# Tiles of four rows per partition in three slots, dots a tile ahead, all large transfers from one queue

## Chip, cores and metric

One core of one Trainium2 chip runs the kernel. The metric is the device time of one execution in microseconds (us), the median of three runs.

## The reference

`initial` and `X` are 16384 x 2048 in float32, `alphas` is 2048 x 1, `bias` has 2048 elements:

```python
scale = X @ alphas
return initial * scale + X + bias
```

Each row of X is reduced with alphas to one number, which scales the same row of initial; X and bias are added. 134.2 MB are read twice (X, initial) and 134.2 MB are written.

## The kernel before

A tile is 256 rows: 128 partitions with ROWS = 2 consecutive rows each, so that a partition's share of one transfer is 4096 contiguous elements (16 KB). There are 64 tiles of three large transfers, 2 MB each: X into `x_tiles`, initial into `init_tiles`, and the result, which takes the place of initial in `init_tiles`, out to memory. Both buffers have SLOTS = 4 slots; tile n lies in slot n mod 4.

At the start ScalarE's queue loads alphas and bias as one row each (L200, L201). TensorE spreads them over 128 partitions with a row of ones, into PSUM (`alphas_all` L122, `bias_all` L127), where they stay.

All work on the tiles is VectorE's, in this order for one tile: `dots` (L135, per row of a partition one multiply with a running sum, and a small instruction that reads the sum into `scales`), `shifts` (L142, X + bias in place), `mixes` (L151, initial x scale + shifted X, into `init_tiles`). Dots wait for the X of the tile, mixes for its initial and for the dots and shifts of the row.

Two queues issue the large transfers. SyncE's (SP) issues the loads: after the first four tiles, for tile n first X (L91), which waits until the mixes of tile n - 4 are done, then initial (L94), which waits until the store of tile n - 4 has landed. ScalarE's (ACT) issues the store of each tile as soon as its mixes are done (L196). The last tile's initial is loaded, mixed and stored in four half rows (L111, L162, L210; 4 KB per partition), each with a wait of its own.

The queues issue in program order; loops run with `Fori` over passes of four tiles, and the first and last tiles are written out.

Of the kernel before, what the change touches and what calls it, by code (L numbers as in the profile page):

```python
# [7 lines left out]
PARTITIONS = 128  # L24
ROWS = 2
SLOTS = 4
BANK = 512
PIECES = 2
# [3 lines left out]
def rec_scale_program(nc, initial, X, alphas, bias, out):  # L32
    B, D = X.shape
# [3 lines left out]
    assert B % TILE_ROWS == 0 and D % BANK == 0 and D % PIECES == 0 and TILES % SLOTS == 0  # L37
    assert 2 * BANKS <= 8
    PASSES = TILES // SLOTS

    with ExitStack() as ctx:  # L41
# [11 lines left out]
        alphas_row = sbuf("alphas_row", [1, D])  # L53
        bias_row = sbuf("bias_row", [1, D])
        alphas_all = ctx.enter_context(nc.psum_tensor("alphas_all", [PARTITIONS, D], F32))
        bias_all = ctx.enter_context(nc.psum_tensor("bias_all", [PARTITIONS, D], F32))

# [5 lines left out]
        last_init_loaded = [sem(f"last_init_loaded{i}") for i in range(ROWS * PIECES)]  # L63
        last_stored = sem("last_stored")
        last_mixes_done = sem("last_mixes_done")
        stored = [sem(f"stored{s}") for s in range(SLOTS)]
        dots_done = sem("dots_done")
        shifts_done = sem("shifts_done")
        mixes_done = sem("mixes_done")

        def tile_of(dram, row0):

            return dram[bass.ds(row0, TILE_ROWS), :].rearrange("(p r) d -> p r d", p=PARTITIONS)

        LAST = SLOTS - 1
        LAST_ROW0 = (TILES - 1) * TILE_ROWS
        PIECE = D // PIECES

        def piece(c):
            return slice(c * PIECE, (c + 1) * PIECE)  # L80

        block = ctx.enter_context(nc.Block())

        @block.sync
        def _(sp):
            def load_again(n, s):

                row0 = n * (SLOTS * TILE_ROWS) + s * TILE_ROWS

                sp.wait_ge(mixes_done, n * (SLOTS * ROWS) + (s + 1 - SLOTS) * ROWS)  # L90
                sp.dma_start(x_tiles[:, s], tile_of(X, row0)).then_inc(x_loaded[s], DMA_DONE)  # L91

                sp.wait_ge(stored[s], n * DMA_DONE)
                sp.dma_start(init_tiles[:, s], tile_of(initial, row0)).then_inc(init_loaded[s], DMA_DONE)  # L94


            for s in range(SLOTS):
                sp.dma_start(x_tiles[:, s], tile_of(X, s * TILE_ROWS)).then_inc(x_loaded[s], DMA_DONE)
                sp.dma_start(init_tiles[:, s], tile_of(initial, s * TILE_ROWS)).then_inc(init_loaded[s], DMA_DONE)
            with sp.Fori(1, PASSES - 1) as n:  # L100
                for s in range(SLOTS):
                    load_again(n, s)
            for s in range(SLOTS - 1):
                load_again(PASSES - 1, s)

            sp.wait_ge(mixes_done, (TILES - SLOTS) * ROWS)
            sp.dma_start(x_tiles[:, LAST], tile_of(X, LAST_ROW0)).then_inc(x_loaded[LAST], DMA_DONE)
            sp.wait_ge(stored[LAST], (PASSES - 1) * DMA_DONE)
            for r in range(ROWS):
                for c in range(PIECES):  # L110
                    sp.dma_start(init_tiles[:, LAST, r, piece(c)],  # L111
                                 tile_of(initial, LAST_ROW0)[:, r, piece(c)]).then_inc(
                                     last_init_loaded[r * PIECES + c], DMA_DONE)


        @block.tensor
        def _(pe):
            pe.wait_ge(ones_ready, 1)
            pe.wait_ge(alphas_loaded, DMA_DONE)
            for b in range(BANKS):  # L120
                cols = slice(b * BANK, (b + 1) * BANK)
                nc.tensor.matmul(alphas_all[:, cols], ones[:], alphas_row[:, cols],  # L122
                                 start=True, stop=True).then_inc(alphas_spread, 1)
            pe.wait_ge(bias_loaded, DMA_DONE)
            for b in range(BANKS):
                cols = slice(b * BANK, (b + 1) * BANK)
                nc.tensor.matmul(bias_all[:, cols], ones[:], bias_row[:, cols],  # L127
                                 start=True, stop=True).then_inc(bias_spread, 1)

        @block.vector  # L130
        def _(dve):
            def dots(n, s):
                dve.wait_ge(x_loaded[s], n * DMA_DONE + DMA_DONE)
                for r in range(ROWS):
                    nc.vector.tensor_tensor_reduce(  # L135
                        out=products[:, r], in0=x_tiles[:, s, r], in1=alphas_all[:], scale=1.0,
                        scalar=0.0, op0=ALU.mult, op1=ALU.add,
                        accum_out=scales[:, s, r:r + 1]).then_inc(dots_done, 1)

            def shifts(s):  # L140
                for r in range(ROWS):
                    nc.vector.tensor_tensor(x_tiles[:, s, r], x_tiles[:, s, r], bias_all[:],  # L142
                                            ALU.add).then_inc(shifts_done, 1)

            def mixes(n, s):
                dve.wait_ge(init_loaded[s], n * DMA_DONE + DMA_DONE)
                for r in range(ROWS):
                    slices = n * (SLOTS * ROWS) + (s * ROWS + r + 1)
                    dve.wait_ge(dots_done, slices)
# [34 lines left out]
            for s in range(SLOTS):  # L184
                dots(PASSES - 1, s)
                shifts(s)
                if s < LAST:
                    mixes(PASSES - 1, s)
# [53 lines left out]
```

## Time and profile before

| | |
|---|---|
| time, median of 3 runs | 943.84 us (943.83 to 944.17) |
| span of the profiled execution | 942.2 us; its own time is not listed apart from the three runs, the median is 1.6 us above the span |
| VectorE (DVE) busy | 859.3 us, 91% of the span |
| TensorE matmul (PE) busy | 14.0 us, all at the start |
| ScalarE, SyncE | no computation, they issue transfers |
| moved by DMA | 402.69 MB in 28517 packets, mean 427 GB/s over the span |
| DMA queue of SyncE / of ScalarE | 268.44 MB / 134.24 MB |

Read it with the 40 slices of the span in mind: a digit is the busy share of an engine in tenths, the GB/s row gives what all 16 DMA engines of the core moved in a slice of 23.6 us. A line number is one of the kernel before. "Idle before" is the time in which an engine stood ahead of a group of instructions, and what ended it. "To landing" is the time from the issue of a transfer until its last semaphore increment. SPq and ACTq are the queues of SyncE and ScalarE. The timeline merges instructions of one kind that follow each other (x2), and instructions on VectorE overlap by less than a tenth of a microsecond.

### The profile page before, as it was taken

To read this page: it belongs to the slowest core of one execution; us is meant where nothing else is said; L and a number is where in the kernel's file an instruction comes from. 1 tells how busy PE (TensorE), PEld (TensorE's weight loads), DVE (VectorE), ACT (ScalarE), POOL (GpSimd) and SP (SyncE) were. 2 spreads that over 40 slices of the span, in tenths; PEclk is the share of its full clock that TensorE was granted. 3 is DMA by queue.
4 is the path that set the end of the run, shared out by engine and by line. 5 is a ranking of instruction groups with operands and counts; after the bars stand their busy time and mean duration, and the time that the engine had idled before them with its cause. 6 is when DMAs were issued, how large, how long until landed. Compare 5 with 4: busy or idle time off the path is not lost. (4 is left out here: it accounts for less than half of the span.)

```text
span 942.2 us, 1529 instructions
## 1 busy us (share of the span) xinstructions
PE 14.0 (1%) x16; PEld 5.2 (1%) x16; DVE 859.3 (91%) x515; POOL 0.2 (0%) x4
## 2 busy tenths in 40 slices
PE   5000000000000000000000000000000000000000
PEld 2000000000000000000000000000000000000000
DVE  4999999989989998899999988989889898898997
POOL 0000000000000000000000000000000000000000
DMA  9999999999999999999999999999999999999998
GB/s 383 425 429 432 433 430 431 431 434 429 431 431 434 427 433 431 431 430 431 433 430 431 431 431 431 429 433 430 431 431 432 430 431 432 430 432 431 431 431 344
DMA packets 28517, 402.69 MB, mean 427 GB/s; under 512 B 3170, under 2 KB 3170, under 8 KB 4194
## 3 DMA queue, kind: packets, MB, share of 16 engines
q1 hardware_dynamic: 18864, 268.44, 66.8%
q10 hardware_dynamic: 9652, 134.24, 33.3%
q14 instruction: 1, 0.01, 0.0%
HBM read 268.45 MB, written 134.22 MB: 427 GB/s over the span
## 5 line engine op out<-in xcount | busy, mean ns | idle before, releaser
L135 DVE CUSTOM_DVE_ANT_0 products<-x_tiles,alphas_all 128x2048 f32<-128x2048 f32 x128 | 287.6, 2284 | 76.3 <-DMA x_tiles<-in_r_X_dram 66.6
L151 DVE SCALAR_TENSOR_TENSOR init_tiles<-init_tiles,scales,x_tiles 128x2048 f32<-128x2048 f32 x126 | 290.2, 2343 | 0.0
L142 DVE TENSOR_TENSOR x_tiles<-x_tiles,bias_all 128x2048 f32<-128x2048 f32 x128 | 286.6, 2280 | 2.3 <-PE bias_all L127 2.3
L135 DVE DVE_READ_ACCUMULATOR2_ANT scales<- 128x1 f32 x128 | 10.5, 82 | 0.0
L122 PE MATMUL alphas_all<-alphas_row,ones 1*128 1x512 f32 x8 | 7.2, 1072 | 3.5 <-DMA alphas_row<-in_L_rec_alphas_dram 3.5
L127 PE MATMUL bias_all<-bias_row,ones 1*128 1x512 f32 x8 | 7.0, 1056 | 0.0
L162 DVE SCALAR_TENSOR_TENSOR init_tiles<-init_tiles,scales,x_tiles 128x1024 f32<-128x1024 f32 x4 | 4.9, 1279 | 0.1
L127 PEld LDWEIGHTS bias_all<-bias_row,ones 1*128 1x128 f32 x8 | 2.7, 333 | 4.2 <-issue 4.2
L122 PEld LDWEIGHTS alphas_all<-alphas_row,ones 1*128 1x128 f32 x8 | 2.5, 327 | 6.6 <-issue 6.6
L167 DVE MEMSET ones<- 1x128 f32 x1 | 0.2, 165 | 0.8 <-PEq L229 0.8
L229 POOL MEMSET const-bfloat16-1.0<- 128x1 bf16 x1 | 0.1, 102 | 0.0
L229 POOL MEMSET const-uint8-127<- 128x1 uint8 x1 | 0.1, 101 | 0.0
L229 POOL MEMSET const-float32-0.0<- 128x1 f32 x1 | 0.1, 99 | 0.2 <-issue 0.2
L229 POOL MEMSET const-float32-1.0<- 128x1 f32 x1 | 0.1, 98 | 0.0
## 6 DMA issues: line engine op xcount, KB each, us to landing
x_tiles<-in_r_X_dram SPq DMA_DIRECT2D x64, 2048.0 KB, 44.8
init_tiles<-in_r_initial_dram SPq DMA_DIRECT2D x63, 2048.0 KB, 38.4
out_dram<-init_tiles ACTq DMA_DIRECT2D x63, 2048.0 KB, 13.7
init_tiles<-in_r_initial_dram SPq DMA_DIRECT2D x4, 512.0 KB, 35.9
out_dram<-init_tiles ACTq DMA_DIRECT2D x4, 512.0 KB, 2.8
alphas_row<-in_L_rec_alphas_dram ACTq DMA_DIRECT2D x1, 8.0 KB
bias_row<-in_L_rec_bias_dram ACTq DMA_DIRECT2D x1, 8.0 KB
```

Source lines behind the costliest of these rows:

```text
L122: nc.tensor.matmul(alphas_all[:, cols], ones[:], alphas_row[:, cols], start=True, stop=True).then_inc(alphas_spread, 1)
L127: nc.tensor.matmul(bias_all[:, cols], ones[:], bias_row[:, cols], start=True, stop=True).then_inc(bias_spread, 1)
L135: nc.vector.tensor_tensor_reduce(out=products[:, r], in0=x_tiles[:, s, r], in1=alphas_all[:], scale=1.0, scalar=0.0, op0=ALU.mult, op1=ALU ...
L142: nc.vector.tensor_tensor(x_tiles[:, s, r], x_tiles[:, s, r], bias_all[:], ALU.add).then_inc(shifts_done, 1)
L151: nc.vector.scalar_tensor_tensor(out=init_tiles[:, s, r], in0=init_tiles[:, s, r], scalar=scales[:, s, r:r + 1], in1=x_tiles[:, s, r], op0 ...
L162: nc.vector.scalar_tensor_tensor(out=init_tiles[:, LAST, r, piece(c)], in0=init_tiles[:, LAST, r, piece(c)], scalar=scales[:, LAST, r:r + ...
L167: nc.vector.memset(ones[:], 1.0).then_inc(ones_ready, 1)
L229: nc = _bacc.Bacc("TRN2", target_bir_lowering=False, num_devices=1)
```

## The change

- A tile is 512 rows, ROWS = 4 (32 KB per partition and transfer, 4 MB per transfer), 32 tiles, SLOTS = 3. `products` keeps one row instead of two, and the rows of alphas and bias are staged inside the last slot of `init_tiles`, so that initial of tile 2 waits for `bias_spread`.
- alphas and bias are loaded as 16 parts of 128 elements, each part padded by 4 elements.
- SyncE issues all large transfers, the stores too. For tile n: store n when its mixes are done, X of tile n + 3 into the same slot, a wait for store n to land, initial of tile n + 3. ScalarE's queue has the two small loads alone.
- VectorE runs the dots and shifts of tile n + 1 ahead of the mixes of tile n, dot and shift of a row in turn. Every dot waits for the dot before it (one row of `products`).
- At the end X of the last tile is issued ahead of initial of the tile before it; the last tile is handled in three whole rows and two half rows.

The diff, cut to its core:

```diff
-ROWS = 2
-SLOTS = 4
+ROWS = 4
+SLOTS = 3
...
-        products = sbuf("products", [PARTITIONS, ROWS, D])
+        products = sbuf("products", [PARTITIONS, D])
...
+    PIECES = [(r, 0, D) for r in range(ROWS - 1)] + [(ROWS - 1, 0, D // 2), (ROWS - 1, D // 2, D // 2)]
+        staging = init_tiles[0:1, SLOTS - 1].rearrange("p r d -> p (r d)")
...
         def _(sp):
-            def load_again(n, s):
-                row0 = n * (SLOTS * TILE_ROWS) + s * TILE_ROWS
-                sp.wait_ge(mixes_done, n * (SLOTS * ROWS) + (s + 1 - SLOTS) * ROWS)
-                sp.dma_start(x_tiles[:, s], tile_of(X, row0)).then_inc(x_loaded[s], DMA_DONE)
-                sp.wait_ge(stored[s], n * DMA_DONE)
-                sp.dma_start(init_tiles[:, s], tile_of(initial, row0)).then_inc(init_loaded[s], DMA_DONE)
+            def store(k, n, s):
+                sp.wait_ge(mixes_done, k * (SLOTS * ROWS) + (s + 1) * ROWS)
+                sp.dma_start(tile_of(out, n), init_tiles[:, s]).then_inc(stored[s], DMA_DONE)
+            load_x(0, 0)
+            load_init(0, 0)
+            load_x(1, 1)
+            for s in range(2, SLOTS):
+                load_x(s, s)
+                load_init(s - 1, s - 1)
+            sp.wait_ge(bias_spread, BANKS)
+            load_init(SLOTS - 1, SLOTS - 1)
+            LOADS = PREV // SLOTS
+            with sp.Fori(0, LOADS - 1) as k:
+                for s in range(SLOTS):
+                    store(k, k * SLOTS + s, s)
+                    load_x(k * SLOTS + (s + SLOTS), s)
+                    sp.wait_ge(stored[s], k * DMA_DONE + DMA_DONE)
+                    load_init(k * SLOTS + (s + SLOTS), s)
+            for n in range((LOADS - 1) * SLOTS, PREV):
+                s, after = n % SLOTS, n + SLOTS
+                store(n // SLOTS, n, s)
+                if after < TILES:
+                    load_x(after, s)
...
+                if after == LAST:
+                    sp.wait_ge(stored[PREV_SLOT], PREV // SLOTS * DMA_DONE)
+                    load_init(PREV, PREV_SLOT)
+                    sp.wait_ge(stored[LAST_SLOT], LAST // SLOTS * DMA_DONE)
+                    for i, (r, c, w) in enumerate(PIECES):
+                        sp.dma_start(init_tiles[:, LAST_SLOT, r, c:c + w],
+                                     tile_of(initial, LAST)[:, r, c:c + w]).then_inc(last_init_loaded[i], DMA_DONE)
+            store(PREV // SLOTS, PREV, PREV_SLOT)
+            for i, (r, c, w) in enumerate(PIECES):
+                sp.wait_ge(last_mixes_done, i + 1)
+                sp.dma_start(tile_of(out, LAST)[:, r, c:c + w],
+                             init_tiles[:, LAST_SLOT, r, c:c + w]).then_inc(last_stored, DMA_DONE)
...
         def _(dve):
+            def dots_and_shifts(k, s):
+                dve.wait_ge(x_loaded[s], k * DMA_DONE + DMA_DONE)
+                for r in range(ROWS):
+                    dot(k * SLOTS + s, s, r)
+                    shift(s, r)
...
+            dots_and_shifts(0, 1)
+            PERIODS = PREV // SLOTS
+            with dve.Fori(0, PERIODS) as k:
+                for s in range(1, SLOTS - 1):
+                    dots_and_shifts(k, s + 1)
+                    mixes(k, s)
+                dots_and_shifts(k + 1, 0)
+                mixes(k, SLOTS - 1)
+                dots_and_shifts(k + 1, 1)
+                mixes(k + 1, 0)
...
         def _(act):
-            def store(n, s):
-                act.wait_ge(mixes_done, n * (SLOTS * ROWS) + (s + 1) * ROWS)
-                act.dma_start(tile_of(out, n * (SLOTS * TILE_ROWS) + s * TILE_ROWS),
-                              init_tiles[:, s]).then_inc(stored[s], DMA_DONE)
```

Three places of the order, first SyncE's queue in its loop. Before, one tile (the queue's waits stand in brackets; REGISTER_ALU and ISA rows without a tile compute addresses and counts):

```order
L91 ISA [waits mixes_done]
L91 DMA x_tiles<-in_r_X_dram 128x4096
L93 REGISTER_ALU
L94 DMA init_tiles<-in_r_initial_dram 128x4096 [waits stored0]
L90 REGISTER_ALU
```

And now, one tile of the same loop (out_dram is the result):

```order
L96 ISA [waits mixes_done]
L96 DMA out_dram<-init_tiles 128x8192
L88 ISA
L88 DMA x_tiles<-in_r_X_dram 128x8192
L113 ISA
L91 DMA init_tiles<-in_r_initial_dram 128x8192 [waits stored0]
L95 REGISTER_ALU
```

The store has moved from ScalarE's queue to the head of the tile's group in this one, the group is for tiles twice as large, and the wait on stored0 is for the store issued two transfers earlier.

Second, the end of SyncE's queue in the changed kernel, from the store of tile 27 on (after these rows stand only the stores of the last tile's pieces):

```order
L96 DMA out_dram<-init_tiles 128x8192 [waits mixes_done]
L88 DMA x_tiles<-in_r_X_dram 128x8192
L96 DMA out_dram<-init_tiles 128x8192 [waits mixes_done]
L88 DMA x_tiles<-in_r_X_dram 128x8192
L91 DMA init_tiles<-in_r_initial_dram 128x8192 [waits stored0]
L130 DMA init_tiles<-in_r_initial_dram 128x2048 [waits stored1]
L130 DMA init_tiles<-in_r_initial_dram 128x2048 x2
L130 DMA init_tiles<-in_r_initial_dram 128x1024 x2
L96 DMA out_dram<-init_tiles 128x8192 [waits mixes_done] x2
```

In order: store 27, X 30, store 28, X 31, initial 30, initial 31 in pieces, stores 29 and 30. X 31 has moved ahead of initial 30.

Third, VectorE in its loop. Before, one tile:

```order
L135 ISA products,scales<-x_tiles,alphas_all 128x2048 [waits x_loaded0]
L135 ISA scales 128x1
L135 ISA products,scales<-x_tiles,alphas_all 128x2048
L135 ISA scales 128x1
L142 TENSOR_TENSOR x_tiles<-x_tiles,bias_all 128x2048 x2
L149 ISA [waits init_loaded0]
L151 SCALAR_TENSOR_TENSOR init_tiles<-init_tiles,scales,x_tiles 128x2048 [waits shifts_done,dots_done]
```

Now the last of four rows' dots and shifts of tile n + 1, the mixes of tile n, and the wait at which tile n + 2 begins:

```order
L159 ISA products,scales<-x_tiles,alphas_all 128x2048 [waits dots_done]
L159 ISA scales 128x1
L165 TENSOR_TENSOR x_tiles<-x_tiles,bias_all 128x2048
L176 ISA
L180 SCALAR_TENSOR_TENSOR init_tiles<-init_tiles,scales,x_tiles 128x2048 [waits init_loaded1,shifts_done,dots_done]
L180 SCALAR_TENSOR_TENSOR init_tiles<-init_tiles,scales,x_tiles 128x2048 x3
L170 ISA
L158 ISA [waits x_loaded0]
```

The mixes stand a tile behind the dots, with one set of waits for four rows, and the shift follows its own dot.

## Rows read from the trace of the kernel before

**Rows 1.** The page: span, busy time, slices of DMA share and GB/s, packets.

```profile
span 942.2 us, 1529 instructions
...
PE 14.0 (1%) x16; PEld 5.2 (1%) x16; DVE 859.3 (91%) x515; POOL 0.2 (0%) x4
...
DMA  9999999999999999999999999999999999999998
GB/s 383 425 429 432 433 430 431 431 434 429 431 431 434 427 433 431 431 430 431 433 430 431 431 431 431 429 433 430 431 431 432 430 431 432 430 432 431 431 431 344
DMA packets 28517, 402.69 MB, mean 427 GB/s; under 512 B 3170, under 2 KB 3170, under 8 KB 4194
```

**Rows 2.** Windows: stretch, length, busy us of four engines, clock, DMA share, GB/s.

```profile
100.00:500.00 400.00, 0.00 (x0) 0.00 (x0) 369.01 (x219) 0.00 (x0) 1.00 1.01 431
500.00:900.00 400.00, 0.00 (x0) 0.00 (x0) 366.85 (x219) 0.00 (x0) 1.00 1.01 431
```

**Rows 3.** Waits: engine and line, releaser: us in total, times, longest.

```profile
DVE products L135 <- DMA x_tiles<-in_r_X_dram: 66.6, 57, 1.2
```

**Rows 4.** Timeline, VectorE, 26 to 122 us: start, length, what.

```profile
26.44 2.28 DVE L135 CUSTOM_DVE_ANT_0 products<-x_tiles,alphas_all 128x2048 f32<-128x2048 f32 x1
...
53.11 2.28 DVE L135 CUSTOM_DVE_ANT_0 products<-x_tiles,alphas_all 128x2048 f32<-128x2048 f32 x1
...
121.39 2.29 DVE L135 CUSTOM_DVE_ANT_0 products<-x_tiles,alphas_all 128x2048 f32<-128x2048 f32 x1 [1.17 <-DMA x_tiles<-in_r_X_dram]
```

**Rows 5.** Timeline, the last tile: start, length, what, idle before.

```profile
924.91 2.29 DVE L135 CUSTOM_DVE_ANT_0 products<-x_tiles,alphas_all 128x2048 f32<-128x2048 f32 x1 [1.24 <-DMA x_tiles<-in_r_X_dram]
...
933.90 4.87 DVE L162 SCALAR_TENSOR_TENSOR init_tiles<-init_tiles,scales,x_tiles 128x1024 f32<-128x1024 f32 x4
935.22 3.92 ACTq L210 DMA_DIRECT2D out_dram<-init_tiles  x4
```

**Rows 6.** The page, large DMA issues: count, KB each, median us to landing.

```profile
x_tiles<-in_r_X_dram SPq DMA_DIRECT2D x64, 2048.0 KB, 44.8
init_tiles<-in_r_initial_dram SPq DMA_DIRECT2D x63, 2048.0 KB, 38.4
out_dram<-init_tiles ACTq DMA_DIRECT2D x63, 2048.0 KB, 13.7
```

**Rows 7.** Windows of the first microseconds.

```profile
1.00:2.00 1.00, 0.00 (x0) 0.00 (x0) 0.00 (x0) 0.00 (x0) 1.00 1.23 221
2.00:3.00 1.00, 0.00 (x0) 0.00 (x0) 0.00 (x0) 0.00 (x0) 1.00 0.43 82
```

**Rows 8.** Windows of the hole at the end.

```profile
932.00:933.00 1.00, 0.00 (x0) 0.00 (x0) 1.00 (x1) 0.00 (x0) 1.00 0.65 274
933.00:934.00 1.00, 0.00 (x0) 0.00 (x0) 0.91 (x2) 0.00 (x0) 1.00 0.13 53
...
935.00:936.00 1.00, 0.00 (x0) 0.00 (x0) 1.00 (x2) 0.00 (x0) 1.00 0.00 0
```

**Rows 9.** Windows of the last stores, in 4 KB packets.

```profile
936.00:941.00 5.00, 0.00 (x0) 0.00 (x0) 2.77 (x3) 0.00 (x0) 1.00 1.00 403
...
938.00:939.00 1.00, 0.00 (x0) 0.00 (x0) 0.78 (x1) 0.00 (x0) 1.00 1.04 414
```

**Rows 10.** The last stores: ns to issue, us to landing.

```profile
L210 ACTq DMA_DIRECT2D out_dram<-init_tiles x4: 338/338/339, 935.2 to 938.8; - x4
...
DMA to landing us min/median/max: 2.6/2.8/2.9
```

**Rows 11.** Waits of SyncE's own queue.

```profile
SPq L94 <- DMA out_dram<-init_tiles: 777.6, 59, 14.0
```

**Rows 12.** Timeline of the start: first dot, first shift, first stores.

```profile
10.68 2.29 DVE L135 CUSTOM_DVE_ANT_0 products<-x_tiles,alphas_all 128x2048 f32<-128x2048 f32 x1 [9.69 <-PE alphas_all L122]
...
17.51 4.48 DVE L142 TENSOR_TENSOR x_tiles<-x_tiles,bias_all 128x2048 f32<-128x2048 f32 x2 [2.32 <-PE bias_all L127]
...
26.69 27.00 ACTq L196 DMA_DIRECT2D out_dram<-init_tiles  x3
```

More of the change, by code:

```diff
@@ L69, in rec_scale_program, with tile_of, bank_of_row @@
         mixes_done = sem("mixes_done")
[L71 to L80, printed above, removed]
+        last_mixes_done = sem("last_mixes_done")
+        def tile_of(dram, n):
+            return dram[bass.ds(n * TILE_ROWS, TILE_ROWS), :].rearrange("(p r) d -> p r d", p=PARTITIONS)
+        def bank_of_row(row, b):
+            parts = BANK // PART
+            return row[:, b * parts:(b + 1) * parts, :]
         block = ctx.enter_context(nc.Block())
@@ L100, in _, with load_x @@
[L100 to L113, printed above, removed]
+            def load_x(n, s):
+                sp.dma_start(x_tiles[:, s], tile_of(X, n)).then_inc(x_loaded[s], DMA_DONE)
@@ L131, in _, with dot, shift, mixes @@
         def _(dve):
-            def dots(n, s):
-                dve.wait_ge(x_loaded[s], n * DMA_DONE + DMA_DONE)
-                for r in range(ROWS):
[L135 to L140, printed above, removed]
-                for r in range(ROWS):
[L142 to L149, printed above, removed]
-                    dve.wait_ge(shifts_done, slices)
+            def dot(n, s, r):
+                if not isinstance(n, int) or n or r:
+                    dve.wait_ge(dots_done, n * ROWS + r)
+                nc.vector.tensor_tensor_reduce(
+                    out=products[:], in0=x_tiles[:, s, r], in1=alphas_all[:], scale=1.0,
+                    scalar=0.0, op0=ALU.mult, op1=ALU.add,
+                    accum_out=scales[:, s, r:r + 1]).then_inc(dots_done, 1)
+            def shift(s, r):
+                nc.vector.tensor_tensor(x_tiles[:, s, r], x_tiles[:, s, r], bias_all[:],
+                                        ALU.add).then_inc(shifts_done, 1)
+            def dots_and_shifts(k, s):
+                dve.wait_ge(x_loaded[s], k * DMA_DONE + DMA_DONE)
+                for r in range(ROWS):
+                    dot(k * SLOTS + s, s, r)
+                    shift(s, r)
+            def mixes(k, s):
+                dve.wait_ge(dots_done, (k * SLOTS + s) * ROWS + ROWS)
+                dve.wait_ge(shifts_done, (k * SLOTS + s) * ROWS + ROWS)
+                dve.wait_ge(init_loaded[s], k * DMA_DONE + DMA_DONE)
+                for r in range(ROWS):
                     nc.vector.scalar_tensor_tensor(
@@ L167, in _ @@
             nc.vector.memset(ones[:], 1.0).then_inc(ones_ready, 1)
             dve.wait_ge(alphas_spread, BANKS)
-            dots(0, 0)
+            dve.wait_ge(x_loaded[0], DMA_DONE)
+            for r in range(ROWS):
+                dot(0, 0, r)
             dve.wait_ge(bias_spread, BANKS)
-            shifts(0)
+            for r in range(ROWS):
+                shift(0, r)
             mixes(0, 0)
-            for s in range(1, SLOTS):
-                dots(0, s)
-                shifts(s)
-                mixes(0, s)
@@ L178, in _ @@
-            with dve.Fori(1, PASSES - 1) as n:
-                for s in range(SLOTS):
-                    dots(n, s)
-                    shifts(s)
-                    mixes(n, s)
[L184 to L188, printed above, removed]
+            dots_and_shifts(0, 1)
[8 more added lines that the diff above has]
+                mixes(k + 1, 0)
@@ L189, in _ @@
+            for n in range(PERIODS * SLOTS + 1, LAST):
+                dots_and_shifts((n + 1) // SLOTS, (n + 1) % SLOTS)
+                mixes(n // SLOTS, n % SLOTS)
             mix_last()
@@ L192, in _, with parts_of @@
         def _(act):
[L193 to L215 removed]
+            def parts_of(vector):
+                return vector.rearrange("p (a d) -> p a d", a=SPRAY)
+            act.dma_start(alphas_row, parts_of(alphas.rearrange("d a -> a d"))).then_inc(alphas_loaded, DMA_DONE)
+            act.dma_start(bias_row, parts_of(bias.rearrange("(a d) -> a d", a=1))).then_inc(bias_loaded, DMA_DONE)
 _INS = ['r_initial', 'r_X', 'L0_rec_alphas', 'L0_rec_bias']
```

63 lines of the change are left out of this document (27 added, 36 removed).

## The prediction

> **What bounds the kernel now.** I read the page first. VectorE is busy 91% of the span, the DMA row shows 9 in every slice but the last, and the GB/s row stays between 425 and 434 from the second slice to the last but one [rows 1]. Two stretches of 400 us both give 431 GB/s at a DMA share of 1.01 [rows 2]. So the DMA engines set the pace and VectorE is close behind. The waits agree: the dots wait for X 57 times, never more than 1.2 us, 66.6 us in all [rows 3]; no mix waits.
>
> The timeline gives both rates. While VectorE still works off its late start, the dot of tile 1 starts at 26.44 and that of tile 3 at 53.11 [rows 4]: four rows per partition cost it **26.67 us** (per row 2.2 for the dot, 2.2 for the shift, 2.27 for the mix). Later, with the wait in it, the first dot of tile 8 starts at 121.39 and that of tile 63 at 924.91 [rows 4, 5]: 55 tiles in 803.5 us, 14.61 us each. A tile is three transfers of 2,048 KB [rows 6], so one takes **4.870 us** and a 4 MB one would take 9.740 us. 189 transfers (all but store 62 and the last tile's init and store) lie up to the dot at 924.91, so the start costs 924.91 - 189 x 4.870 = **4.5 us**, as the slow second window suggests [rows 7].
>
> The end: X of the last tile lands at 924.9, its two dots and shifts take 9 us, and the DMA engines run empty meanwhile: 274 GB/s in 932 to 933, then 53, and 0 in 935 to 936 [rows 8]. The first half-row mix ends near 935.2, its store is issued at 935.22 [rows 5], and bytes flow from 936, 0.8 us after. That hole is some 3 us, then come 2 MB of stores in 4 KB packets and about 1 us to the end of the span. The span is 942.2 us against a median of 943.84, so 1.6 us lie around it.
>
> **The change, part by part.** No byte and no arithmetic instruction is removed: 128 dots, 128 shifts and 128 rows of mixes stay. What moves is the following.
>
> 1. *Larger packets.* A partition's share of a transfer grows from 16 KB to 32 KB. Per DMA engine the 24 packets of three 2 MB transfers become 12 for the same bytes. What does a packet cost beside its bytes? At 431 GB/s an engine takes 16384 x 16 / 431 = 608 ns for 16 KB [rows 2]. The 4 KB packets of the last stores ran at 414 GB/s in the best microseconds and at 403 over five [rows 9], 158 and 163 ns each. With time = a + bytes x b, a is (4 x 158 - 608) / 3 = 8 ns, or 14 ns from the mean. The other end is 0, if size has no part in it. Those last stores are also fed piece by piece behind 1.2 us mixes, which depresses them, so I lie below the better row and nearer to it than to 0: **a = 6 ns**. A gain of more than 14 ns nothing supports; below 0 would need long packets to be slower, which no row suggests.
> The Trainium skill ("DMA: Bandwidth & Descriptors", "Why small descriptors are slow") gives about 3 fixed cycles per packet, which at the 850 MHz of that page's section "Where 436 GB/s comes from" is an estimated 3.5 ns; by it the time below would be 945.2 instead of 943.4. No single row here shows the cycles.
>
> 2. *The tail, where four-row tiles cost.* In the new order of the queue, X 30 is the 89th transfer (31 X, 30 init, 28 stores). From before's rate it lands at 4.5 + 89 x 9.740 = 871.3; the 712 long packets save 712 x 6 ns = 4.3 us: **867.1**. VectorE waits for it, since a tile takes 26.7 of 29.1 us. After it VectorE must do dots and shifts 30, mixes 29, dots and shifts 31, mixes 30: two whole tiles, 53.3 us, and only then can store 30 be issued: 920.4. The DMA engines meanwhile have store 28, X 31, init 30, init 31 and store 29, 5 x 9.69 = 48.5 us, and run empty at 915.6. First bytes of store 30 come 0.8 us after the last mix: 921.2. So the hole of 3 us becomes one of about **5.6 us**. Store 30 lasts to 930.9. The pieces of tile 31 are mixed in 9.2 us (three rows at 2.27, two halves at 1.2), inside store 30, so their stores follow without a gap: 9.9 us for 4 MB in 8 KB and 4 KB packets. Last bytes 940.8, end of the span 941.8, time **943.4**. Before, only 2 MB were left after the hole; now it is 8 MB. X 31 lands 19.4 us after X 30 and is needed after 26.7; init 30 is needed after 44.3 and lands after 29; both hidden.
>
> 3. *One queue.* SP now issues the stores, 0.34 us each [rows 10]; ACT's issues go. Queued behind store n on SP are X n+3 (same condition, so no later) and the wait for store n to land ahead of init n+3. Before, SP stood at that wait for 777.6 us [rows 11] and it cost nothing, since the queue was deep: X took 44.8 us to land [rows 6]. Now, from the landing of X n+2 (call it 0): init n+2 until 9.7, store n until 19.4, X n+3 until 29.1. Store n lands some 0.7 us or more after its bytes (a 0.5 MB piece takes 2.6 to 2.9 us, of which 1.2 are bytes and 0.8 issue [rows 10]), init n+3 is issued by 21 to 23 and has 6 us of cover; store n+1 is issued at 26.7 + 0.4 with init n+3 ahead of it until 38.8. Cost nothing. If the cover went, each tile would wait in full.
>
> 4. *The start.* Dots of tile 0 wait for 4 MB: start near 14.2 instead of 10.68 [rows 12]; store 0 is issued at 41 instead of 26.69. The six first transfers keep the DMA engines busy to 4.5 + 58.4 = 63. Init 2 waits for the bias in PSUM, there at 17.5 [rows 12], with 48 us of transfers ahead. Store 1 comes at 85, queue until 92: the tightest point, 7 us. By tile 4 VectorE waits for X again. Cost nothing. Alphas and bias spread over more engines reach a place where nobody waits for them.
>
> 5. *Dots and shifts alternate, a tile ahead.* Same durations and count. Each dot waits for the previous dot, a shift ago, and mixes wait for results a tile old: nothing. In tile 0 four dots follow each other: at most 0.1 us each, in cover. It is the running ahead that puts mixes 29 between dots 30 and 31 in part 2.
>
> The sum against before's own span of 942.2: with a = 0 the chain of part 2 ends at 946.0, +3.8 for the tail; the packets take back 4.2; 941.8, no change.
>
> **Rivals.**
> *R1, packets cost more:* with a = 10 ns, the time is 943.4 - 0.712 x 4 = 940.6; with 14 ns, 937.7. It becomes faster by over 0.2% from a = 8 ns on. For it the mean of 403, against it that this mean holds gaps.
> *R2, the change of packet size doesn't happen or gives nothing:* 32 KB runs cut into 16 KB, or the 608 ns being all bytes. a = 0: 947.6, slower. It is slower by over 0.2% below a = 2.7 ns. For it: that 431 GB/s may be a plain limit; against it the drop at 4 KB.
> *R3, the single queue stops where a store ends:* before, a store shared the engines with loads of another queue, which could fill any stop. Now X n+3 stands behind it. At 0.7 us for each of 28 stores the time is 963; it decides from 0.08 us per store on. Against it: four stores in a row kept a share of 1.00 in 936 to 941 [rows 9]. The Trainium skill (same page, "Anatomy of one DMA") has a semaphore update wait until the last byte is confirmed, which it makes most of 2 us; whether the ring behind it waits too no run here shows, and if it did by 2 us per store the time would be near 1000.
>
> **Numbers.** Forecast 0.50, R1 0.24, R2 0.19, R3 0.07. A measurement of this kernel can tell about 0.2% (1.9 us) from no change. Forecast is "same"; R1 is faster; R2 and R3 slower. Range 940.4 (a = 10 ns) to 948.0 (a = 0 and a little of R3).
>
> **What would show it.** DMA packets near 15,000 instead of 28,517 [rows 1] (32 KB kept whole), and 432.5 to 433.5 GB/s in 100 to 900; 431 is R2, 434 or more is R1, less than 430 is R3. Waits for X of about 2.4 us per tile. DMA at 0 GB/s for 5 to 6 us around 915 to 921, and VectorE without a gap for the 53 us before. If VectorE waits for init, or the GB/s row dips mid-kernel, part 3 is wrong; if the first dot starts after 16 us, part 4.

## The result, and the profile after

The changed kernel takes **946.8 us** (median of 7 runs, 945.99 to 947.77) against 943.92 (7 runs, 943.83 to 944.17): ratio 1.0029, 95% interval 1.0018 to 1.0039. It is slower by 2.9 us. The forecast was 943.4 with a range up to 948.0: the time lies in the range, but "same" was the likeliest case and the measured one is "slower". The ratios in this document are taken from a kernel's fast runs alone (within 1.5% of its fastest), the medians from all of its runs, so that in e3, e7 and e10, whose runs scatter more, the median gives the larger loss.

The page of the changed kernel, the lines that answer to [rows 1] and [rows 6]:

```profile
span 945.0 us, 1102 instructions
...
PE 14.0 (1%) x16; PEld 5.1 (1%) x16; DVE 856.7 (91%) x514; POOL 0.2 (0%) x4
...
GB/s 400 422 422 440 424 440 426 437 427 440 427 437 429 436 430 436 430 434 430 436 430 437 429 437 427 437 430 437 427 438 426 440 427 438 426 438 387 423 355 355
DMA packets 15041, 402.68 MB, mean 426 GB/s; under 512 B 1696, under 2 KB 1728, under 8 KB 2240
...
x_tiles<-in_r_X_dram SPq DMA_DIRECT2D x32, 4096.0 KB, 30.6
init_tiles<-in_r_initial_dram SPq DMA_DIRECT2D x31, 4096.0 KB, 19.4
out_dram<-init_tiles SPq DMA_DIRECT2D x31, 4096.0 KB, 21.4
```

15041 packets: the 32 KB runs are kept whole. The GB/s row swings between 422 and 440 since a slice of 23.6 us now holds two or three transfers of 9.7 us; three of the last four slices are lower than before. Windows of the changed kernel (columns as in [rows 2]), the middle and the hole:

```profile
100.00:500.00 400.00, 0.00 (x0) 0.00 (x0) 369.98 (x222) 0.00 (x0) 1.00 1.00 433
500.00:860.00 360.00, 0.00 (x0) 0.00 (x0) 331.89 (x200) 0.00 (x0) 1.00 1.00 433
...
918.00:919.00 1.00, 0.00 (x0) 0.00 (x0) 1.00 (x2) 0.00 (x0) 1.00 0.01 0
...
920.00:924.00 4.00, 0.00 (x0) 0.00 (x0) 4.00 (x3) 0.00 (x0) 1.00 0.00 0
924.00:925.00 1.00, 0.00 (x0) 0.00 (x0) 1.00 (x1) 0.00 (x0) 1.00 1.22 524
```

433 GB/s, as forecast (432.5 to 433.5), and 6 us without a byte, 918 to 924, where before there were 3 [rows 8]. The wait of the dots and the end in the timeline, in the columns of [rows 3] and [rows 5]:

```profile
DVE products L159 <- DMA x_tiles<-in_r_X_dram: 60.4, 26, 2.8
```

```profile
869.89 2.29 DVE L159 CUSTOM_DVE_ANT_0 products<-x_tiles,alphas_all 128x2048 f32<-128x2048 f32 x1 [2.27 <-DMA x_tiles<-in_r_X_dram]
...
887.52 9.13 DVE L180 SCALAR_TENSOR_TENSOR init_tiles<-init_tiles,scales,x_tiles 128x2048 f32<-128x2048 f32 x4
...
914.20 9.13 DVE L180 SCALAR_TENSOR_TENSOR init_tiles<-init_tiles,scales,x_tiles 128x2048 f32<-128x2048 f32 x4
923.25 9.26 DVE L190 SCALAR_TENSOR_TENSOR init_tiles<-init_tiles,scales,x_tiles 128x2048 f32<-128x2048 f32 x5
925.62 7.44 SPq L135 DMA_DIRECT2D out_dram<-init_tiles  x5
```

869.89 is the first dot of tile 30. From there VectorE has no gap until 923.25, where the mixes of tile 30 end: 53.36 us, forecast 53.3. But it starts at 869.9, not at the forecast's 867.1. That is 2.8 of the 3.4 us between forecast and result; 0.3 lie behind the mixes (923.25 to the end of the span is 21.7, forecast 21.4), 0.2 around the span (946.8 - 945.0 = 1.8, forecast 1.6).

Why is X 30 late, at a mean rate as forecast? A transfer has landed when the last of the 16 DMA engines has incremented its semaphore. From the packet and semaphore records of the trace, by kernel: how many large packets of 100 to 860 us took over 60 ns longer than their median (the counts move by up to 4 with the exact edges of the stretch), by how much in all, and how far apart the first and the last of the 16 increments of an X transfer are (first tile, near 500 us, last before 875 us):

```
before           packets of 16384 B, over 60 ns late in 100 to 860 us:     0, sum    0.0 us; X spread first 0.8, near 500 us 1.2, last before 875 us 1.6
after            packets of 32768 B, over 60 ns late in 100 to 860 us:    31, sum    7.0 us; X spread first 0.7, near 500 us 3.4, last before 875 us 3.8
e2_halves        packets of 16384 B, over 60 ns late in 100 to 860 us:    22, sum    4.6 us; X spread first 0.8, near 500 us 2.9, last before 875 us 3.3
e4_in_order      packets of 32768 B, over 60 ns late in 100 to 860 us:    36, sum    7.9 us; X spread first 1.1, near 500 us 4.4, last before 875 us 5.2
e9_all_loads     packets of 32768 B, over 60 ns late in 100 to 860 us:     0, sum    0.0 us; X spread first 1.2, near 500 us 1.6, last before 875 us 1.7
e1_two_queues    packets of 32768 B, over 60 ns late in 100 to 860 us:   491, sum  225.5 us; X spread first 1.0, near 500 us 5.6, last before 875 us 9.7
e7_queue_alone   packets of 16384 B, over 60 ns late in 100 to 860 us:  1599, sum  686.5 us; X spread first 1.2, near 500 us 2.6, last before 875 us 3.3
e12_more_turns   packets of 16384 B, over 60 ns late in 100 to 860 us:  1412, sum  576.5 us; X spread first 0.5, near 500 us 3.5, last before 875 us 3.6
e6_size_alone    packets of 32768 B, over 60 ns late in 100 to 860 us:    64, sum   11.2 us; X spread first 1.0, near 500 us 3.9, last before 875 us 5.3
e8_ahead_alone   packets of 16384 B, over 60 ns late in 100 to 860 us:     0, sum    0.0 us; X spread first 1.1, near 500 us 1.4, last before 875 us 1.4
```

In the changed kernel the spread grows to 3.8 us; before, that of X stayed near 1.6 (that of initial, for which no mix waited, reached 3.5). Measured from the mean of the 16, which is what a mean rate gives, the last increment of X 30 comes 3.0 us late (869.7 against 866.8); before, that of X 63 came 1.3 us late (924.9 against 923.6). The 31 late packets add up to 7.0 us, 0.4 us per engine, too little to show in the rate, but they fall on few engines: from one landing to the next the lag of the last engines rises at initial loads alone, each just ahead of a store in the queue. Following the packets of each DMA engine from 150 to 860 us (one starts where the one before ends), 13 engines need 1211.3 to 1212.1 ns for 32 KB with what lies around it, two 1213.1, and one 1214.8; before, all need 608.2 to 608.5 ns for 16 KB.

### The profile page after: what moved, and what is told of

The parts are those of the page before. It is cut to its first block and busy times, and to the rows that moved or that the text cites. A ratio compares the mean times of both kernels' runs of the same rounds, so it can differ in the third digit from the quotient of the medians.

```text
span 945.0 us, 1102 instructions
## 1 busy us (share of the span) xinstructions
PE 14.0 (1%) x16; PEld 5.1 (1%) x16; DVE 856.7 (91%) x514; POOL 0.2 (0%) x4
## 2 busy tenths in 40 slices
DMA packets 15041, 402.68 MB, mean 426 GB/s; under 512 B 1696, under 2 KB 1728, under 8 KB 2240
## 5 line engine op out<-in xcount | busy, mean ns | idle before, releaser
L159 DVE CUSTOM_DVE_ANT_0 products<-x_tiles,alphas_all 128x2048 f32<-128x2048 f32 x128 | 292.0, 2281 | 74.9 <-DMA x_tiles<-in_r_X_dram 60.4
L165 DVE TENSOR_TENSOR x_tiles<-x_tiles,bias_all 128x2048 f32<-128x2048 f32 x128 | 291.9, 2282 | 0.0
L180 DVE SCALAR_TENSOR_TENSOR init_tiles<-init_tiles,scales,x_tiles 128x2048 f32<-128x2048 f32 x124 | 283.1, 2345 | 0.1
L190 DVE SCALAR_TENSOR_TENSOR init_tiles<-init_tiles,scales,x_tiles 128x2048 f32<-128x2048 f32 (+1 forms) x5 | 9.3, 1916 | 0.0
L146 PE MATMUL alphas_all<-init_tiles,ones 1*128 1x512 f32 x8 | 7.2, 1072 | 8.2 <-DMA init_tiles<-in_L_rec_alphas_dram 8.2
L150 PE MATMUL bias_all<-init_tiles,ones 1*128 1x512 f32 x8 | 7.0, 1056 | 0.0
L150 PEld LDWEIGHTS bias_all<-init_tiles,ones 1*128 1x128 f32 x8 | 2.7, 332 | 4.2 <-issue 4.2
L146 PEld LDWEIGHTS alphas_all<-init_tiles,ones 1*128 1x128 f32 x8 | 2.5, 325 | 11.3 <-issue 11.3
## 6 DMA issues: line engine op xcount, KB each, us to landing
out_dram<-init_tiles SPq DMA_DIRECT2D x31, 4096.0 KB, 21.4
```

What stands on the lines that cost most here:

```text
L146: nc.tensor.matmul(alphas_all[:, b * BANK:(b + 1) * BANK], ones[:], bank_of_row(alphas_row, b), start=True, stop=True).then_inc(alphas_spr ...
L150: nc.tensor.matmul(bias_all[:, b * BANK:(b + 1) * BANK], ones[:], bank_of_row(bias_row, b), start=True, stop=True).then_inc(bias_spread, 1)
L159: nc.vector.tensor_tensor_reduce(out=products[:], in0=x_tiles[:, s, r], in1=alphas_all[:], scale=1.0, scalar=0.0, op0=ALU.mult, op1=ALU.ad ...
L180: nc.vector.scalar_tensor_tensor(out=init_tiles[:, s, r], in0=init_tiles[:, s, r], scalar=scales[:, s, r:r + 1], in1=x_tiles[:, s, r], op0 ...
L190: nc.vector.scalar_tensor_tensor(out=init_tiles[:, LAST_SLOT, r, c:c + w], in0=init_tiles[:, LAST_SLOT, r, c:c + w], scalar=scales[:, LAST ...
```

## The experiments

Each kernel is an edit of the changed kernel; the times are medians, and the kernel before, run beside them, took 943.9 to 944.0. The first four test the forecast's terms and the first theory, T1: on one queue some engines fall behind where a store follows a load.

### e1_two_queues

ScalarE's queue issues the stores again; SyncE's only waits for the mixes.

```diff
-                    store(k, k * SLOTS + s, s)
+                    mixed(k, s)
                     load_x(k * SLOTS + (s + SLOTS), s)
...
+            with act.Fori(0, ROUNDS) as k:
+                for s in range(SLOTS):
+                    store(k, k * SLOTS + s, s)
```

> The changed kernel with its stores issued by ScalarE's queue again; sizes, slots and the order on VectorE stay. Theory T1 (on one queue, some of the 16 DMA engines lose 0.1 to 0.4 us where a store follows a load, so that one engine ends up 3.8 us behind and X 30 lands late): the 16 increments of an X transfer spread over less than 2 us at the end instead of 3.8, X 30 lands at 867.6 to 868.2 instead of 869.9, time 944.3 to 945.0. Rival T2 (the lag comes with 32 KB packets, whatever the queue): spread 3.8 us, time 946.8 as the changed kernel. Both: the hole before store 30 stays at 5 to 6 us.

Measured: **969.2 us**, ratio 1.026 (1.023 to 1.028). Neither T1 nor T2 expected that. Its windows:

```profile
100.00:500.00 400.00, 0.00 (x0) 0.00 (x0) 364.02 (x217) 0.00 (x0) 1.00 1.00 428
500.00:860.00 360.00, 0.00 (x0) 0.00 (x0) 318.11 (x192) 0.00 (x0) 1.00 0.98 411
```

The rate falls as the kernel goes on, with a DMA share of 0.98 to 1.00: the 491 late packets cost 225.5 / 16 = 14 us per engine, and at a share of 0.98 the engines are also empty for some 7 us of the last 360. A second queue is no cure for the lag: with 4 MB tiles and dots a tile ahead it costs 22 us more than one.

### e2_halves

```diff
             def load_x(n, s):
-                sp.dma_start(x_tiles[:, s], tile_of(X, n))
+                for h in range(2):
+                    sp.dma_start(x_tiles[:, s, 2 * h:2 * h + 2], tile_of(X, n)[:, 2 * h:2 * h + 2])
```

and so for initial and stores.

> The changed kernel with each large transfer issued as two of 16 KB per partition, in the same order on the same queue. A packet costs 5.3 ns beside its bytes by the two traces (608.3 and 1211.3 ns), so X 30 lands 712 x 5.3 ns = 3.8 us later. T1 (lag made by turns from load to store, of which there are as many): 950.7. T2 (lag made by long packets): spread back to under 2 us, 948.6. Packet size worth nothing: 946.8.

Measured: **950.9 us**, ratio 1.0072 (1.0059 to 1.0085), with its spread at 3.3 us: T1's number; T2 falls, since 16 KB packets lag too. Windows:

```profile
100.00:500.00 400.00, 0.00 (x0) 0.00 (x0) 366.89 (x219) 0.00 (x0) 1.00 1.01 430
500.00:860.00 360.00, 0.00 (x0) 0.00 (x0) 330.03 (x199) 0.00 (x0) 1.00 1.01 430
```

430 instead of 433 GB/s. Its first dot of tile 30 starts at 873.90, 4.0 us later than the changed kernel's. So long packets are worth 4 us, about as forecast (4.3).

### e3_rows2_slots6

`ROWS = 2`, `SLOTS = 6`, and alphas and bias staged in two slots of initial.

> The changed kernel with ROWS 2 and SLOTS 6 (same bytes in flight, one queue, dots a tile ahead; bias staged one slot earlier). The tail after the last but one X is then 26.7 us on VectorE against eight transfers of 4.87 = 39 us: no hole. All transfers back to back: 4.5 + 192 x 4.867 = 939, + 1.0 + 1.8 = 941.8 without a lag. T1: twice as many turns, so a lag of 4 to 6 us: 945.5 to 948. T2: 16 KB packets, lag under 2 us: 942 to 943.5.

Measured: **1006.8 us**, ratio 1.049 (1.043 to 1.055), 983 to 1026 from run to run; the profiled run is one of 1016.0. No theory expected so much. From 150 us on many slices of its page stand between 357 and 403 GB/s. One queue with tiles of 2 MB per transfer is something else than one queue with 4 MB; the transfer's size alone is not it, as e2 has 2 MB transfers too, two of a kind in a row.

### e4_in_order

```diff
-            dots_and_shifts(0, 1)
-            PERIODS = PREV // SLOTS
-            with dve.Fori(0, PERIODS) as k:
...
+            PERIODS = LAST // SLOTS
+            with dve.Fori(1, PERIODS) as k:
+                for s in range(SLOTS):
+                    dots_and_shifts(k, s)
+                    mixes(k, s)
...
-                if after < PREV:
+                if after < LAST:
                     sp.wait_ge(stored[s], len(range(s, after, SLOTS)) * DMA_DONE)
                     load_init(after, s)
```

> The changed kernel with dots, shifts and mixes of one tile in turn, no tile ahead, and initial of tile 30 loaded ahead of store 28; 4 rows, 3 slots, one queue stay. If the hole is the price of two tiles on VectorE behind X 30, then behind X 31 stand only its dots and shifts and one row of mixes, 17.6 + 2.3 + 0.8 = 20.7 us, against initial 31 and stores 29 and 30, 29.1 us: no hole, 5.4 us less, 941.4 (T1 with the lag of 3.8 us kept in it). If the hole has another cause: 946.8 or more.

Measured: **940.9 us**, ratio 0.9959 (0.9946 to 0.9972): 5.9 us less than the changed kernel, and 3.0 less than the kernel before. Its timeline at the end, and the window in which the last tile is still being worked on:

```profile
900.63 2.29 DVE L156 CUSTOM_DVE_ANT_0 products<-x_tiles,alphas_all 128x2048 f32<-128x2048 f32 x1 [2.44 <-DMA x_tiles<-in_r_X_dram]
...
918.43 9.27 DVE L187 SCALAR_TENSOR_TENSOR init_tiles<-init_tiles,scales,x_tiles 128x2048 f32<-128x2048 f32 x5
920.81 7.25 SPq L132 DMA_DIRECT2D out_dram<-init_tiles  x5
```

```profile
915.00:920.00 5.00, 0.00 (x0) 0.00 (x0) 4.91 (x4) 0.00 (x0) 1.00 0.99 426
920.00:925.00 5.00, 0.00 (x0) 0.00 (x0) 5.00 (x3) 0.00 (x0) 1.00 0.93 398
```

From the landing of the last X it is 17.8 us to the first mix, and initial 31 and stores 29 and 30 are there to fill them: no hole. The lag now stands at the very end instead: the last 16 increments of the stores are spread over 5.2 us.

The two surprises asked for a theory of the stalls. T3: the rows read and written at a time meet in the memory, by their distance. T4: it depends on the traffic, not on addresses. The next four separate these, and take the parts of the change one by one.

### e5_two_queues_shifted

The kernel of e1, its stores of tiles 0 to 29 written three tiles further (the last three of them to tiles 0 to 2), so that the rows of the result are in other places.

```diff
-            with act.Fori(0, ROUNDS) as k:
+            with act.Fori(0, ROUNDS - 1) as k:
                 for s in range(SLOTS):
-                    store(k, k * SLOTS + s, s)
+                    store(k, k * SLOTS + s + SLOTS, s)
+            for s in range(SLOTS):
+                store(ROUNDS - 1, s, s)
```

> The kernel of e1_two_queues, with the stores of tiles 0 to 29 going to another place of the result: store n to tile n + 3, stores 27 to 29 to tiles 0 to 2 (the same bytes, packets, queues and waits; only the rows that are written at a time are others). T1 has fallen: with two queues single packets took up to 1.5 us longer than their 1.21 us, and the time was 969.2. Theory T3 (memory): a packet is held up when the rows read and the rows written at the same time meet in the memory, which depends on the distance between the two: the stalls change by far more than half, and the time is under 955 or over 985. Rival T4 (traffic: long packets of two queues beside each other, whatever their addresses): 964 to 973 as before.

Measured: **970.0 us**, ratio 1.0282 (1.0267 to 1.0297), against 969.2. Another distance, the same time: for the distance tried, T3 falls.

### e6_size_alone

The edits of e1 and e4 together: what is left of the change is tile size and slots, with the staging, the alternation of dots and shifts and the pieces of the last tile.

> The tile size and slots of the change alone: 4 rows, 3 slots, but stores on ScalarE's queue and dots, shifts, mixes of one tile in turn as before (small vectors staged as in the change). Sum: 4.5 + 96 x 9.69 = 934.7, + 1 to 2 of lag, + 1.0 + 1.8 = 938.5 to 939.5 under T3, since the store of tile n then runs beside the loads of tile n + 1, one tile away as in the kernel before, which had no stalls after its start. T4: 960 or more, as e1_two_queues.

Measured: **951.7 us**, ratio 1.0084 (1.0071 to 1.0097), with single runs from 944.07 to 953.84; the profiled one is that of 944.07 (span 942.3), so the trace doesn't show the median. The time lies between what T3 (939.5 at most) and T4 (960 at least) had, so it is neither's. Larger tiles on two queues are no gain either, and beside e4 (940.9) the second queue costs 11 us.

### e7_queue_alone

`ROWS = 2`, `SLOTS = 4` and the edit of e4: the kernel before with all large transfers on SyncE's queue (dot and shift of a row in turn, and the staging, stay).

> The queue of the change alone: 2 rows, 4 slots, in order on VectorE, all large transfers on SyncE's queue. No hole at the end (behind the last X stand its initial and two stores, 14.6 us, against 9 + 1.2 + 0.8 on VectorE). Sum: 4.5 + 192 x 4.867 = 938.9, + 1.0 + 1.8 = 941.7 without stalls, up to 945 with a lag as in the changed kernel. T4 in its form 'a single queue with 16 KB packets stalls, as in e3': 980 or more.

Measured: **1011.4 us**, ratio 1.0576 (1.0551 to 1.0601), as T4 had it (980 or more). Windows:

```profile
50.00:100.00 50.00, 0.00 (x0) 0.00 (x0) 49.64 (x30) 0.00 (x0) 1.00 1.01 428
100.00:500.00 400.00, 0.00 (x0) 0.00 (x0) 361.32 (x216) 0.00 (x0) 1.00 1.00 404
500.00:860.00 360.00, 0.00 (x0) 0.00 (x0) 311.91 (x185) 0.00 (x0) 1.00 1.00 404
```

A DMA share of 1.00 at 404 GB/s, with packets of 16 KB. So one queue alone costs 54 us by the ratio, 67 by the median, at the old tile size.

### e8_ahead_alone

`ROWS = 2`, `SLOTS = 4` and the edit of e1: the look-ahead is left.

> The look-ahead of the change alone: 2 rows, 4 slots, stores on ScalarE's queue, dots and shifts a tile ahead. From the last X but one: two tiles of 13.33 and 0.8 on VectorE, 27.5 us, against five transfers of 4.87, 24.4: a hole of 3.1 us as before, so 943.9 if nothing stalls. Stores now run later beside loads, two tiles away instead of one: under T3 this may stall (950 or more); T4 says it doesn't, since packets and queues are those of before.

Measured: **947.9 us**, ratio 1.0041 (1.0028 to 1.0054). Windows:

```profile
50.00:100.00 50.00, 0.00 (x0) 0.00 (x0) 50.00 (x32) 0.00 (x0) 1.00 0.99 406
100.00:500.00 400.00, 0.00 (x0) 0.00 (x0) 369.58 (x220) 0.00 (x0) 1.00 1.01 431
500.00:860.00 360.00, 0.00 (x0) 0.00 (x0) 331.77 (x199) 0.00 (x0) 1.00 1.01 431
```

Of the loss of 3.9 us, 50 x 25 / 431 = 2.9 stand between 50 and 100 us, at 406 GB/s, while the first stores run; why the rate falls there, no run shows, nor where the last 1.0 us is. From 100 us on not one packet is late, as T4 has it, though its time of 943.9 did not come.

The last four are about T5 (on one queue a packet is held up where an engine turns from loads to a store) and about the price of the hole.

### e9_all_loads

```diff
             def store(k, n, s):
                 sp.wait_ge(mixes_done, k * (SLOTS * ROWS) + (s + 1) * ROWS)
-                sp.dma_start(tile_of(out, n), init_tiles[:, s]).then_inc(stored[s], DMA_DONE)
+                sp.dma_start(init_tiles[:, s], tile_of(X, n)).then_inc(stored[s], DMA_DONE)
```

> The changed kernel with every 4 MB store replaced by a load of the same size (X of the tile into the slot of initial, same place in the queue, same waits); only the last tile is stored. Addresses (T3) and packet size with two queues did not explain the stalls. Theory T5: on one queue a packet is held up where a DMA engine turns from loads to a store, and the engines that this hits fall behind. Without such turns: packets over 60 ns late vanish after the start, the 16 increments of X 30 come within 1.5 us instead of 3.8, X 30 lands 2.1 to 2.7 us earlier, time 944.1 to 944.7. Rival T6 (the lag is that of a DMA engine at long reads): 946.8 and the same lag.

Measured: **947.8 us**, ratio 1.0041 (1.0028 to 1.0054). Late packets and spread are as T5 has them: none from 100 to 860 us, spread of X 1.7 us instead of 3.8. The time isn't, and its windows say why:

```profile
100.00:500.00 400.00, 0.00 (x0) 0.00 (x0) 371.55 (x223) 0.00 (x0) 1.00 1.00 431
500.00:860.00 360.00, 0.00 (x0) 0.00 (x0) 331.46 (x200) 0.00 (x0) 1.00 1.00 432
```

Its packets take a little longer all through: 1218 ns in the median of the packet records, against 1213 in the changed kernel, and 15 of the engines need 1214.0 to 1214.4 ns for 32 KB, nearly as much as the slowest one there. Why, no run here shows. The increments of X 30 split the two effects: their mean comes 1.1 us later than in the changed kernel (867.9), from the longer packets, and the last stands 1.1 us behind the mean instead of 3.0. The first dot of tile 30 starts at 869.12, so 0.8 us earlier instead of 2.1 to 2.7; behind it 2 us are lost, where the last stores begin (59 late packets after 850 us). So without stores in the queue the lag is gone, and it is worth 1.9 us at the landing of X 30; the run's total can't price it. That it is the turn, and not the stores as such, this run can't tell.

### e10_mixes_only

The kernel of e7 without dots and shifts of tiles 1 to 63; the mixes use the scale of tile 0.

> The kernel of e7_queue_alone (1011 us) without dots and shifts from tile 1 on: the same transfers in the same order on one queue, a third of VectorE's work. T5 (turns): stalls stay, 980 or more. Rival T7 (VectorE's traffic holds the packets up): under 950, since the transfers alone take 941.7.

Measured: **1003.5 us**, ratio 1.0544 (1.0489 to 1.0599). With a third of VectorE's work the stalls stay (413 and 392 GB/s in the two windows): T7 falls.

### e11_no_last_shifts

```diff
-            def dots_and_shifts(k, s):
+            def dots_and_shifts(k, s, shifted=True):
...
-                    shift(s, r)
+                    if shifted:
+                        shift(s, r)
```

`shifted` is False for tiles 30 and 31.

> The changed kernel without the shifts of tiles 30 and 31. It prices the hole: after X 30 VectorE has 35.7 us of work instead of 53.3, less than the 48.5 us of transfers ahead of store 30, so the DMA engines don't run empty: 946.8 - 5.4 = 941.4. If the hole were not on the path: 946.8.

Measured: **941.8 us**, ratio 0.9975 (0.9965 to 0.9986): 5.0 us less than the changed kernel. Its timeline:

```profile
871.51 2.29 DVE L159 CUSTOM_DVE_ANT_0 products<-x_tiles,alphas_all 128x2048 f32<-128x2048 f32 x1 [2.28 <-DMA x_tiles<-in_r_X_dram]
...
891.18 2.29 DVE L159 CUSTOM_DVE_ANT_0 products<-x_tiles,alphas_all 128x2048 f32<-128x2048 f32 x1 [1.34 <-DMA x_tiles<-in_r_X_dram]
...
900.96 9.14 DVE L182 SCALAR_TENSOR_TENSOR init_tiles<-init_tiles,scales,x_tiles 128x2048 f32<-128x2048 f32 x4 [0.49 <-DMA init_tiles<-in_r_initial_dram]
910.01 9.26 DVE L192 SCALAR_TENSOR_TENSOR init_tiles<-init_tiles,scales,x_tiles 128x2048 f32<-128x2048 f32 x5
```

VectorE now waits for X 31 and for initial 30: the transfers set the pace in the tail too. The hole costs 5 us.

This trace shows one thing more. Up to store 28 the kernel issues the same transfers as the changed kernel, and the mean of the 16 increments of X 30 is the same, 866.7 against 866.8 us. But in this execution the last increment comes 4.8 us behind the mean instead of 3.0, and the first dot of tile 30 starts at 871.51 instead of 869.89. At the same mean rate, the slowest engine alone moved the landing by 1.8 us and the dot by 1.6.

### e12_more_turns

The kernel of e2, with a tile's store and the next X half by half.

```diff
+                for h in range(2):
+                    sp.dma_start(tile_of(out, n)[:, 2 * h:2 * h + 2], init_tiles[:, s, 2 * h:2 * h + 2]).then_inc(stored[s], DMA_DONE)
+                    sp.dma_start(x_tiles[:, s, 2 * h:2 * h + 2], tile_of(X, after)[:, 2 * h:2 * h + 2]).then_inc(x_loaded[s], DMA_DONE)
```

> The kernel of e2_halves (950.9 us) with the halves of a tile's store and of the next X in turn: store, X, store, X, initial, initial. Same bytes, packets, slots and waits, twice as many turns from load to store. T5: at least as much lag again, 953 or more, and towards the 1011 us of e7 if a turn costs more when it comes soon after another. Rival T8 (what counts is tile size or slots, not turns): 950.9.

Measured: **989.7 us**, ratio 1.0477 (1.0449 to 1.0504), against 950.9 in the order store, store, X, X. Windows:

```profile
100.00:500.00 400.00, 0.00 (x0) 0.00 (x0) 352.94 (x212) 0.00 (x0) 1.00 1.00 410
500.00:860.00 360.00, 0.00 (x0) 0.00 (x0) 311.54 (x187) 0.00 (x0) 1.00 1.00 408
```

Same packets, slots, tile size and bytes; only the order in the queue differs, and with it 39 us. T8 falls, and T5's time (953 or more) came. But the added turn is not where the time goes. Below is the mean time from one transfer to the next, by the mean of the 16 increments of each, 150 to 850 us, in the order of the queue (a and b are the halves of a tile, S is a store, I is initial):

```
e2_halves        Sa 4.88   Sb 5.02   Xa 4.67   Xb 4.89   Ia 4.89   Ib 4.90 us
e12_more_turns   Sa 4.89   Xa 4.85   Sb 4.87   Xb 4.85   Ia 5.25   Ib 6.07 us
e7_queue_alone   S  4.91   X  4.83   I  5.89 us
```

The turn that e12 adds, from Xa to Sb, costs nothing: both take 4.9 us, as everywhere, and 6 of some 1400 late packets stand there in the order of time. The loss, 1.5 us per tile, is in the two initial loads ahead of the next tile's store, and in e7 in the initial load too. So T5 falls in the form in which it was put, "a turn from load to store costs". What is left: stores in the same queue are needed for it (e9), the order decides how much (e12 against e2), and the time is lost in initial loads ahead of a store. 22 late packets become 1412 when the store runs shrink from 4 MB to 2 MB with a load between them.

## Why the prediction was right and wrong

**The tail (part 2) was right.** VectorE without a gap for 53.36 us (53.3), no bytes for 6 us (5.6), stores of tile 31 without a gap. e11 takes the work out and gets 5.0 us back, e4 takes the look-ahead out and gets 5.9.

**Packets (part 1): the size was right.** Packets kept whole, 433 GB/s, and 2 x 608.3 - 1211.3 = 5.3 ns saved per long packet on most engines against 6 taken; e2 prices the term at 4 us in place of 4.3.

**The step that failed** is the landing of X 30 in part 2, "4.5 + 89 x 9.740 = 871.3; the 712 long packets save 712 x 6 ns = 4.3 us: 867.1". It has no term for one DMA engine falling behind the others on the single queue; part 3 put that at nothing ("Cost nothing"). VectorE's first dot of tile 30 came at 869.9, 2.8 us later. 0.5 us are the 0.7 ns by which a was too large. 1.7 us are lag: the forecast carried over from before a last engine 1.3 us behind the mean, and it was 3.0 us behind. (From the first to the last increment it is 3.8 us instead of 1.6.) The last 0.6 us lie in the mean of the increments, and no run assigns them. That such a lag moves the landing by itself is shown by e11 and e9: the same mean and a slower last engine in the one, a later mean and a faster last engine in the other. Before, no packet was late; the changed kernel has 31 late packets, all at the end of an initial load with a store next. Its runs also differ by 1.8 us instead of 0.3.

**One queue (part 3): "cost nothing" was wrong.** The waits on SyncE's queue and the cover were as worked out up to 866 us. There the fast engines had nothing behind X 30 until store 28 was issued at 867.65 (the slice of 387 GB/s), while the slowest still worked on X 30: that cost the path nothing, and it took the lag away, since the next X landed within 0.4 us. But the order itself costs: e9 shows that without stores in the queue the lag vanishes, e12 that with another order of the same transfers the cost becomes 39 us. It doesn't follow that two queues would have been better here: at this tile size they are 22 us slower with dots ahead (e1) and 11 us in order (e6 against e4), while at the old size one queue is the slower by 54 us or more (e7). What the single queue is worth changes its sign with the size of the tiles. R3 came nearest, with a loss from stores and loads on the single ring, and named the point from which it decides (0.08 us per store). It looked for the stop behind the store, where the trace shows the late packets ahead of it, and took it for the same on all engines; measured, it is 0.1 to 0.5 us per late packet up to 860 us, on a few engines. Four stores in a row [rows 9], the evidence taken against it, hold no load at all. The Trainium skill's account of a semaphore update that waits for confirmation ("DMA: Bandwidth & Descriptors", "Anatomy of one DMA"), which it gives for transfers issued by GpSimd, was no reason for a stop here: a ring that stood for 2 us in every 29.1 us tile would have moved an estimated 433 x 29.1 / 31.1 = 405 GB/s, and 433 were measured.

**R1 and R2.** With a = 8 ns or more R1 is out; R2's time (947.6) lies near the result, nearer than the forecast's, but by luck: its mechanism is absent, with 15041 packets and 433 GB/s. The 3 fixed cycles per packet of the Trainium skill (the same page, "Why small descriptors are slow"), an estimated 3.5 ns, lie below the 5.3 measured. The time of 945.2 that goes with them was nearer to the result than the forecast's by luck: the missing time is lag, not a cheaper packet.

**The start (part 4)** cost nothing, as said: the first dot came at 15.4 (the alphas, spread over 16 engines, landed later, after 7.3 us), the first store at 42.9, and VectorE waited for X from 141 us on, tile 5 instead of tile 4. **Part 5** held: per tile VectorE needs what it needed.

**What stays open.** Why packets of initial loads ahead of a store are held up, and only on some engines; why store runs of 2 MB are so much worse than runs of 4 MB (e3, e7, e10, e12: 990 to 1011 us; the changed kernel, e2, e4: 941 to 951), and why 32 KB packets on two queues stall with (e1) and, less, without (e6) the look-ahead while 16 KB packets on two queues don't after 100 us. For one distance between addresses, and for two thirds of VectorE's work, it was shown that the stalls don't come from them; the skew of the engines itself, as a cause of further stalls, wasn't tried. That the lag is missing in the time too is read from the landings and the first dot of tile 30, not shown by a run that takes the lag away at the same packet price.

## What to carry to other kernels

A transfer lands with its slowest DMA engine: where a transfer's landing starts the last chain, use the measured landings or the compute engine's starts, and leave a few microseconds for lag, rather than bytes over mean rate. Count what the compute engine must still do after the last load lands: work a tile ahead is worth nothing there when the engine is faster than the transfers, and costs a tile's work behind the load; here in-order work with larger tiles on one queue (e4) is 0.4% faster than the kernel before and 0.6% faster than the changed one. On a DMA-bound kernel the order of loads and stores in the queues is a parameter of its own, and its effect depends on the tile size: on one queue the kernels here with store runs of 4 MB had medians of 951 us or less, those with runs of 2 MB of 989.7 or more. Try it on the chip together with the tile size, since neither part alone tells what both do.

## What the runs showed of the hardware

- At a DMA share of 1.00 a single core moved 389 (e3, 500 to 860 us) to 433 GB/s with the same bytes, by the order of loads and stores in the queue and the length of their runs.
- A packet costs some 5 ns beside its bytes: in a mix of loads and stores one took 608.3 ns for 16 KB and 1211.3 for 32 KB. With loads alone 32 KB took 1214.
- A transfer lands with the last of 16 DMA engines, and that one can fall behind while the mean stays: X 30 at 869.7 and 871.5 us in two kernels that are the same up to there, with the mean of the increments at 866.8 and 866.7.
- The stalls of a program differ from run to run: 983 to 1026 us in e3, 944 to 954 in e6, against 943.8 to 944.2 in the kernel before, which has none after its start.
